# Packed loads, identities made on the chip, other engine orders, and epsilon added by an empty third group

## The chip, the cores and the metric

The kernel runs on one Trainium2 chip, on all 8 of its cores. Each core works on 256 of the 2048 tokens and holds all weights; nothing is exchanged between cores. The metric is the time in microseconds of the slowest core. The engines of a core are named as in the profile: PE (TensorE, with PEld for its weight loads), DVE (VectorE), ACT (ScalarE), POOL (GpSimd) and SP (SyncE, which here only issues DMAs).

## What is computed

One decoder layer on x of 32 sequences x 64 tokens x 128 channels, cut to what matters:

```python
def layernorm(x, eps=1e-5):
    m, v = mean(x), var(x)
    return (x - m) / sqrt(v + eps)

x = x + self_attention(layernorm(x))            # 16 heads of 8, causal, rotary on even/odd pairs
x = x + cross_attention(layernorm(x), ctx)      # 16 heads of 8, biases, rotary on halves,
                                                # distance bias per head, mask over keys
logits = layernorm(x) @ W_in.T + b_in           # 8 trees x 255 nodes
# each tree is walked from its root: right where the logit is > 0, 8 nodes are met on the way
x = x + (silu(logits) * on_the_way) @ W_out.T
```

## The kernel before

The 256 tokens of a core are two tiles (`t` = 0, 1) of 128 tokens, two sequences each. The program is written engine by engine: one block for each engine holds its calls in the order in which that engine runs them, and semaphores join the engines. So the order of the calls in the four lists is the schedule, and an engine that waits holds back all that stands behind the wait.

Layer norm of a tile is `take_stats` and `aggregate` (mean and variance), `add_eps`, all on DVE, then `invert` on POOL (power -0.5), then `norm` on DVE. `turn_x` transposes the result on PE with the identity `ident`, and ACT copies it out of PSUM into `xT` (`get_xT`).

Self attention: `project_self` makes queries, keys and their pair-swapped copies with four products. The swapped copies come from weights whose rows the host has permuted, so rotary is two multiplications by tables (`rotate_self`) and two additions (`add_k`, `add_q`). `mask_keys` makes four copies of the keys, each with one head of every four left (some on ACT, some on DVE). For each group `j` of four heads, `biases` writes the mask into a score bank (a product with a bf16 identity), `scores` adds the products, DVE takes the maximum (`find_max`) and subtracts it (`shift`), PE transposes (`turn_scores`), ACT takes exponentials (`exps`), and `attend` multiplies by the values, which carry a column of ones for the sums. `invert_sums` and `normalise` divide, `turn_o` and `project_o` follow, and `residual` adds to x. In `biases`, `scores`, `find_max`, `shift`, `turn_scores`, `exps` and `attend` the first argument is a pass: 0 and 1 are self attention of tile 0 and 1, 2 and 3 are cross attention. `row_max` is what `find_max` writes, `shifted` what `shift` writes, `prob` what `exps` writes.

Cross attention has the same stages with `cross_queries` and `cross_swapped`; its keys come from the context (`cross_keys`, `get_cross_keys` on ACT, rotary and masks on POOL), its values by `cross_values` and `get_cross_values` (into `v_cross`), which use the bank `turn_bank[1]` and so stand behind the last exponentials of self attention.

The trees: `logits`, `decide` (on DVE), `silu` (on ACT), `counts` (on PE, which node is on the way), `pick` (DVE), `out_product` (PE), 16 units in a pipeline, then `add_y` and the store.

`keep_clock` multiplies ones into a bank that nobody reads, where PE would have nothing to do.

All loads are issued by SP in one list, 19 before: the first tile of x, the self attention weights (256 KB), the second tile, `ident`, `self_mask` (bf16 identity and causal mask), `rope`, `w_v`, and so on.

## Time and profile before

| | |
|---|---|
| median of 2 runs | 64.13 us (63.2 and 65.06) |
| the profiled execution's own time | 60.81 us |
| its span, slowest core (4) | 59.0 us |
| spans of the 8 cores | 58.6, 55.7, 55.8, 58.8, 59.0, 56.4, 58.8, 56.0 us |
| granted TensorE clock, core 4 | 0.971 |
| busy in core 4 | PE 52.2, DVE 36.9, ACT 26.1, POOL 12.2 us |

The span runs from the first to the last instruction of a core. The execution's time has 1.8 us more around the span of the slowest core. The profiled execution was quicker than either timed run. In each row of a timeline stands where an instruction (or a merged group of them) starts, how long it takes, and in brackets how long its engine had been idle before and what ended that.

### The profile page before, as it was taken

How to read it: one execution, taken by the hardware profiler on the slowest of the kernel's cores; microseconds unless marked ns; L12 is line 12 of the kernel's file. 1: busy time of each engine (PE TensorE's matmuls, PEld its weight loads, DVE VectorE, ACT ScalarE, POOL GpSimd, SP SyncE). 2: the span in 40 equal slices, each digit the busy share in tenths (PEclk: the TensorE clock that was granted, in tenths of full speed). 3: DMA queues.
4: the chain of work that ended last, by engine and by line, in shares of the span. 5: the costliest groups of instructions: out<-in, count | busy, mean ns of one | idle time of the engine just before them, and what ended most of it. 6: DMA issues, size and time to landing. Idle time of an engine off the chain costs nothing.

```text
span 59.0 us, 1381 instructions; the slowest of 8 cores (55.7 to 59.0 us)
## 1 busy us (share of the span) xinstructions
PE 52.2 (88%) x467; PEld 38.1 (65%) x467; DVE 36.9 (63%) x119; ACT 26.1 (44%) x81; POOL 12.2 (21%) x28
## 2 busy tenths in 40 slices
PE   4999069999599999999489999999999999999930
PEld 1331039893164838876177564778999999999910
DVE  0240042939999578448997399626999486759510
ACT  5300010652975332434363022589976675476100
POOL 6530054003378940330330000300011000000000
PEclk9999996569999999999999999999999999999999
DMA  0367999979987100000000000000000000010001
GB/s 0 50 22 185 291 330 240 134 197 294 287 301 301 56 11 0 6 0 0 11 0 0 6 0 0 0 0 0 11 0 0 0 0 0 0 44 0 0 11 44
DMA packets 2902, 4.18 MB, mean 71 GB/s; under 512 B 784, under 2 KB 2192, under 8 KB 2640
## 3 DMA queue, kind: packets, MB, share of 16 engines
q1 hardware_dynamic: 2896, 4.10, 26.7%
q8 instruction: 4, 0.07, 0.5%
q14 instruction: 2, 0.02, 0.1%
HBM read 3.97 MB, written 0.13 MB: 69 GB/s over the span
## 4 chain that ended last, share of the span: by engine, by line
PE 72%; DMA 10%; DVE 9%; SPq 3%; issue 1%; DVEq 0%
PE stream L391 12%; DMA self_mask<-in_self_mask 10%; PE score L366 9%; PE stream L325 9%; PE turn L308 7%; PE score L290 7%; PE turn L226 6%; PE turn L366 4%; PE score L382 2%; PE stream L338 2%; PE score L263 2%; PE score L268 2%; DVE row_max L717 2%; DVE qkT L681 2%; PE stream L219 2%; PE stream L333 1%
## 5 line engine op out<-in xcount | busy, mean ns | idle before, releaser
L562 ACT ACTIVATE prob<-turn 128x256 f32<-128x256 f32 x16 | 5.7, 383 | 7.1 <-PE turn L308 7.0
L872 POOL TENSOR_TENSOR rstd<-var_eps,half 128x1 f32<-128x1 f32 x6 | 3.3, 552 | 24.3 <-DVE var_eps L654 24.3
L391 PE MATMUL stream<-w_out,pick_r 128*128 128x128 f32 x64 | 8.3, 275 | 0.0
L583 ACT ACTIVATE act_r<-score,b_in 128x128 f32<-128x128 f32 x22 | 6.9, 367 | 2.4 <-DVE dec_r L743 2.3
L391 PEld LDWEIGHTS stream<-w_out,pick_r 128*128 128x128 f32 x64 | 7.7, 192 | 0.0
L214 PE MATMUL score<-const-bfloat16-1.0 128*128 128x512 bf16 x15 | 6.4, 578 | 0.8 <-PEq L1033 0.8
L717 DVE TENSOR_REDUCE row_max<-score 128x4 f32<-128x256 f32 x16 | 6.4, 416 | 0.7 <-PE score L290 0.7
L366 PE MATMUL score<-xT,w_in 128*128 128x128 f32 x44 | 6.8, 281 | 0.0
L308 PE MATMUL turn<-ident,shifted 128*128 128x128 f32 x32 | 5.9, 287 | 0.8 <-DVE shifted L721 0.8
L721 DVE TENSOR_TENSOR shifted<-score,row_max 128x256 f32<-128x256 f32 x16 | 6.4, 418 | 0.1
L523 ACT COPY xT<-stream 128x128 f32<-128x128 f32 x6 | 1.6, 266 | 11.0 <-PE stream L219 11.0
L366 PEld LDWEIGHTS score<-xT,w_in 128*128 128x128 f32 x44 | 5.7, 191 | 0.2
L308 PEld LDWEIGHTS turn<-ident,shifted 128*128 128x128 f32 x32 | 3.4, 141 | 2.9 <-DVE shifted L721 2.0
L646 DVE BATCH_NORM_STATS2 stats<-x 128x6 f32<-128x128 f32 x6 | 1.7, 288 | 5.6 <-DMA x<-in_x 5.5
L756 DVE SCALAR_TENSOR_TENSOR pick_r<-score,act_r 128x256 f32<-128x256 f32 x12 | 4.9, 414 | 0.4 <-PE score L382 0.3
L743 DVE TENSOR_SCALAR dec_r<-score,b_in 127x128 bf16<-127x128 f32 x11 | 3.8, 349 | 1.4 <-PE score L366 1.0
L214 PEld LDWEIGHTS score<-const-bfloat16-1.0 128*128 128x128 bf16 x15 | 2.0, 137 | 3.5 <-issue 3.5
L583 ACT ACTIVATE act_r<-turn,b_in 128x128 f32<-128x128 f32 x10 | 3.2, 371 | 1.7 <-DVE dec_r L743 1.6
L658 DVE TENSOR_SCALAR xn<-x,mean_var,rstd 128x128 f32<-128x128 f32 x6 | 2.3, 384 | 2.4 <-POOL rstd L872 2.3
L226 PE MATMUL turn<-xT,w_proj 128*128 128x128 f32 x16 | 3.4, 385 | 0.0
L219 PE MATMUL stream<-ident,xn 128*128 128x128 f32 x6 | 1.9, 321 | 1.7 <-DMA ident<-in_ident 1.6
L290 PE MATMUL score<-kT_self,qkT 32*64 32x256 f32 x32 | 3.3, 400 | 0.0
(80 smaller groups left out, 86.2 us busy)
## 6 DMA issues: line engine op xcount, KB each, us to landing
w_in<-in_w_in SPq DMA_DIRECT2D x1, 1024.0 KB, 9.0
w_out<-in_w_out SPq DMA_DIRECT2D x1, 1024.0 KB, 10.6
w_proj<-in_w_proj SPq DMA_DIRECT2D x2, 256.0 KB, 5.2
rope<-in_rope SPq DMA_DIRECT2D x1, 258.0 KB, 6.0
cross_bias<-in_cross_bias SPq DMA_DIRECT2D x1, 160.0 KB, 3.9
x<-in_x SPq DMA_DIRECT2D x2, 64.0 KB, 3.7
w_v<-in_w_v SPq DMA_DIRECT2D x1, 128.0 KB, 5.9
ctxT<-in_ctx SPq DMA_DIRECT2D x1, 128.0 KB, 5.7
```

The lines of the kernel that those rows point to most:

```text
L214: mm(bank_[:, :], ones[:, 0:P], ones, start=True, stop=True, skip_group_check=True)
L226: last = mm(turn_bank[t][:, n * P:(n + 1) * P], w_proj[:, SELF, n, :], xT[:, t, :], start=True, stop=True)
L290: last = mm(score_bank[j][at, 0:CT], q, k, start=False, stop=True, skip_group_check=True)
L308: last = turn(turn_bank[j % 2][:, m * P:(m + 1) * P], shifted[:, g % T, j, m * P:(m + 1) * P], ident[:, :])
L325: last = mm(product[t][S * b:S * b + S, pair * w:(pair + 1) * w], prob[:, t, j, c:c + S], v[:, 2 * t + b, pair, :, :].rearrange("p a e -> ...
L366: last = mm(logit_bank[n % BANKS][:, u * P:(u + 1) * P], w_in[:, n0:n0 + P], xT[:, t, :], start=True, stop=True)
L391: last = mm(projected[t], pick_r[:, n % RING, u * P:(u + 1) * P], w_out[:, 2 * k + u, :], start=k + u == 0, stop=k == TREES - 1 and u == 1)
L562: activation(prob[:, g % T, j, :], turn_bank[j % 2][:, 0:CT], ACT.Exp).then_inc(exp_done, 1)
L583: last = activation(act_r[:, n % RING, u * P:(u + 1) * P], logit_bank[n % BANKS][:, u * P:(u + 1) * P], ACT.Silu, bias=b_in[:, n % TREES, ...
L717: nc.vector.reduce_max(row_max[:, g % T, j, :], scores_of(j), AX_X).then_inc(max_done, 1)
L721: tt(shifted[:, g % T, j, :].rearrange("p (i k) -> p i k", k=S), scores_of(j), row_max[:, g % T, j, :].unsqueeze(2).to_broadcast([P, GH, S ...
L756: stt(out=halves(pick_r[:, n % RING, :]), in0=got, scalar=0.0, in1=halves(act_r[:, n % RING, :]), op0=ALU.is_equal, op1=ALU.mult).then_inc ...
```

## The change

1. Loads are packed: 11 in place of 19 ahead of the stores. `first` (194 KB) holds the self attention weights for queries and keys, its rotary tables and the head mask; `second` the value weights and the causal mask; `third` (394 KB) the context and all of cross attention's weights, tables and biases; `fourth` the output weights. Rotary tables are no longer held twice; the scale of the scores moves into the head mask.
2. The two identities are made on POOL (`affine_select`), not loaded.
3. The pair-swapped weights are no longer loaded: ACT copies them within SBUF for self attention (`swap_self`, two strided copies, now first in its list), POOL for cross attention (`swap_cross`).
4. Epsilon: the statistics get a third, empty group whose second moment is set once to 128 x 1e-5 (`set_eps`), so that `aggregate` gives the variance with epsilon; `add_eps` is gone and `invert` waits for `aggregate`.
5. `get_cross_values` copies the tiles apart, 8 copies of 64x64 in place of 4 of 64x128, and signals after each tile.
6. `set_mask` moves from DVE to POOL, and `spread_mask` behind `add_cross_keys`.
7. The orders of PE, ACT, DVE and POOL are rewritten.

```diff
-WARM_UP = 12
-AFTER_SCORES = 5
+WARM_UP = 11
...
+            sp.dma_start(x[:, 0, :], io["x"][0:P]).then_inc(x_in[0], 16)
+            sp.dma_start(first[:, :], io["first"]).then_inc(first_in, 16)
+            sp.dma_start(x[:, 1, :], io["x"][P:CT]).then_inc(x_in[1], 16)
+            sp.dma_start(second[:, :], io["second"]).then_inc(second_in, 16)
+            sp.dma_start(third[:, :], io["third"]).then_inc(third_in, 16)
+            sp.dma_start(fourth[:, :, :], io["fourth"]).then_inc(fourth_in, 16)
...
             def turn_x(layer, t):
                 pe.wait_ge(xn_done[t], layer + 1)
-                pe.wait_ge(ident_in, 16)
+                pe.wait_ge(ident_made, 1)
...
+            def project_self_swapped(t):
+                pe.wait_ge(self_swapped, 1)
+                for n in range(2):
+                    last = mm(turn_bank[t][:, CT + n * P:CT + (n + 1) * P], w_swap[:, SELF, n, :], xT[:, t, :],
+                              start=True, stop=True)
+                last.then_inc(qk_ready[t], 1)
...
+            def swap_self():
+                act.wait_ge(first_in, 16)
+                for side in range(2):
+                    last = copy(pairs_of(w_swap[:, SELF])[:, :, side], pairs_of(w_qk[SELF])[:, :, 1 - side])
+                last.then_inc(self_swapped, 1)
...
             def get_cross_values():
                 act.wait_ge(pool_init, 8)
                 act.wait_ge(vc_ready, 1)
-                for a in range(2):
-                    for b in range(2):
-                        last = get_values(v_cross, a, b, 0, T, turn_bank[1][:, 0:CT])
-                last.then_inc(vc_got, 1)
+                for t in range(T):
+                    for a in range(2):
+                        for b in range(2):
+                            last = get_values(v_cross, a, b, 2 * t, 1, turn_bank[1][:, t * P:(t + 1) * P])
+                    last.then_inc(vc_got, 1)
...
-            def add_eps(layer, t):
-                dve.wait_ge(mean_done[t], layer + 1)
-                ts(var_eps[:, t:t + 1], mean_var[:, t, 1:2], EPS, None, ALU.add).then_inc(eps_added[t], 1)
+            def set_eps():
+                nc.vector.memset(stats[:, :, 6:8], 0.0).then_inc(eps_set, 1)
+                nc.vector.memset(stats[:, :, 8:9], D * EPS).then_inc(eps_set, 1)
...
             def invert(layer, t):
-                pool.wait_ge(eps_added[t], layer + 1)
-                tt(rstd[:, t:t + 1], var_eps[:, t:t + 1], half[:, :], ALU.pow).then_inc(rstd_done[t], 1)
+                pool.wait_ge(mean_done[t], layer + 1)
+                tt(rstd[:, t:t + 1], mean_var[:, t, 1:2], half[:, :], ALU.pow).then_inc(rstd_done[t], 1)
...
+            def swap_cross():
+                pool.wait_ge(third_in, 16)
+                for side in range(2):
+                    last = nc.gpsimd.tensor_copy(halves_of(w_swap[:, CROSS])[:, :, side], halves_of(w_qk[CROSS])[:, :, 1 - side])
+                last.then_inc(cross_swapped_w, 1)
...
+            for made in (ident, ident16):
+                nc.gpsimd.affine_select(out=made[:, :], in_=nc.const_aps.tensor(1.0, [P, P], F32), pattern=[[-1, P]],
+                                        base=0, channel_multiplier=1, compare_op=ALU.is_equal, fill=0.0).then_inc(ident_made, 1)
```

**Where the orders move.** PE at the start, before: the warm-up, the first transpose, the four mask products (L263), the projection of tile 0 (L226, four products), the transpose of tile 1, its values (L233), the projection of tile 1, the cross keys (L242).

```order
L214 MATMUL score<-const-bfloat16-1.0 128x512 x12
L219 MATMUL stream<-ident,xn 128x128
L214 MATMUL score<-const-bfloat16-1.0 128x512
L263 MATMUL score<-self_mask 128x256 x4
L226 MATMUL turn<-xT,w_proj 128x128 x4
L219 MATMUL stream<-ident,xn 128x128
L233 MATMUL stream<-w_v,xT 128x128
L226 MATMUL turn<-xT,w_proj 128x128 x4
L242 MATMUL turn<-ctxT,w_proj 128x256 x2
```

After:

```order
L210 MATMUL score<-const-bfloat16-1.0 128x512 x11
L215 MATMUL stream<-ident,xn 128x128
L210 MATMUL score<-const-bfloat16-1.0 128x512
L222 MATMUL turn<-xT,first 128x128 x2
L228 MATMUL turn<-xT,w_swap 128x128 x2
L215 MATMUL stream<-ident,xn 128x128
L263 MATMUL score<-second,ident 128x256 x4
L235 MATMUL stream<-second,xT 128x128
L222 MATMUL turn<-xT,first 128x128 x2
L228 MATMUL turn<-xT,w_swap 128x128 x2
L243 MATMUL turn<-third 128x256
L243 MATMUL turn<-third,w_swap 128x256
```

The projection (L222 with the loaded weights, L228 with the swapped ones) now stands ahead of the mask products, which stand behind the transpose of tile 1.

ACT between self and cross attention, before: the last exponentials of self attention, `get_xT(CROSS, 0)`, `get_oT(SELF, 1)`, the cross values, `get_xT(CROSS, 1)`, the first exponentials of cross attention.

```order
L562 ACTIVATE prob<-turn 128x256 x3
L523 COPY xT<-stream 128x128
L567 COPY oT<-stream 128x128
L528 COPY v_cross<-turn 64x2x8x8 x4
L523 COPY xT<-stream 128x128
L562 ACTIVATE prob<-turn 128x256 x4
```

After:

```order
L571 ACTIVATE prob<-turn 128x256 x3
L536 COPY v_cross<-turn 64x8x8 x8
L521 COPY xT<-stream 128x128
L576 COPY oT<-stream 128x128
L571 ACTIVATE prob<-turn 128x256
L521 COPY xT<-stream 128x128
L571 ACTIVATE prob<-turn 128x256 x4
```

The copies of the cross values, now eight, stand ahead of `get_xT(CROSS, 0)`.

DVE from cross attention of tile 1 to the trees, before: the residual of tile 0 (L639), the last two `find_max` (L717) and `shift` (L721) with its statistics woven in, `norm(FFN, 0)` (L658), then the sums of tile 1 (L729), `normalise` (L733) and the first `decide` (L743).

```order
L639 TENSOR_TENSOR x<-stream,x 128x128
L717 TENSOR_REDUCE row_max<-score 128x4
L646 BN_STATS stats<-x 128x6
L721 TENSOR_TENSOR shifted<-score,row_max 128x256
L650 BN_AGGR mean_var<-stats 128x2
L717 TENSOR_REDUCE row_max<-score 128x4
L654 TENSOR_SCALAR var_eps<-mean_var 128x1
L721 TENSOR_TENSOR shifted<-score,row_max 128x256
L658 TENSOR_SCALAR xn<-x,mean_var,rstd 128x128
L729 RECIPROCAL inv_sum<-stream 128x16
L733 TENSOR_TENSOR o<-stream,inv_sum 128x128
L743 TENSOR_SCALAR dec_r<-score,b_in 127x128 x2
```

After (`find_max` is L724, `shift` L728):

```order
L724 TENSOR_REDUCE row_max<-score 128x4
L728 TENSOR_TENSOR shifted<-score,row_max 128x256
L724 TENSOR_REDUCE row_max<-score 128x4
L728 TENSOR_TENSOR shifted<-score,row_max 128x256
L649 TENSOR_TENSOR x<-stream,x 128x128
L656 BN_STATS stats<-x 128x6
L661 BN_AGGR mean_var<-stats 128x2
L736 RECIPROCAL inv_sum<-stream 128x16
L670 TENSOR_SCALAR xn<-x,mean_var,rstd 128x128
L740 TENSOR_TENSOR o<-stream,inv_sum 128x128
L750 TENSOR_SCALAR dec_r<-score,tree 127x128 x2
```

The residual of tile 0 and its statistics stand behind the last `shift`, and `norm(FFN, 0)` (L670) behind the reciprocals of tile 1's sums (L736).

## Rows read from the trace of the kernel before

**Rows 1.** The spans and granted clocks of all cores: one fast and the slowest

```profile
core 1: 55.7 us, clock 1.000
...
core 4: 59.0 us, clock 0.971
```

**Rows 2.** The chain of waits of core 4: start, length, what

```profile
2.58 5.77 DMA self_mask<-in_self_mask
...
56.55 0.29 DVE x L761
```

**Rows 3.** Timeline, core 4: start, length, engine, line, operation, idle before

```profile
0.77 5.28 PE L214 MATMUL score<-const-bfloat16-1.0 128*128 128x512 bf16 x12 [0.77 <-PEq L1033]
...
1.17 0.42 SPq L180 DMA_DIRECT2D w_proj<-in_w_proj  x1
...
1.98 0.36 POOL L909 MEMSET v_self<- 64x32 f32 x2
...
3.45 0.55 POOL L872 TENSOR_TENSOR rstd<-var_eps,half 128x1 f32<-128x1 f32 x1 [1.11 <-DVE var_eps L654]
...
7.30 0.29 DVE L646 BATCH_NORM_STATS2 stats<-x 128x6 f32<-128x128 f32 x1 [2.92 <-DMA x<-in_x]
...
7.61 0.30 PE L219 MATMUL stream<-ident,xn 128*128 128x128 f32 x1 [1.56 <-DMA ident<-in_ident]
...
8.40 0.61 PE L263 MATMUL score<-self_mask 128*128 128x256 bf16 x4 [0.27 <-DMA self_mask<-in_self_mask]
...
8.67 0.57 DVE L658 TENSOR_SCALAR xn<-x,mean_var,rstd 128x128 f32<-128x128 f32 x1 [0.67 <-POOL rstd L872]
...
8.84 1.46 PE L226 MATMUL turn<-xT,w_proj 128*128 128x128 f32 x8
...
10.97 1.98 PE L226 MATMUL turn<-xT,w_proj 128*128 128x128 f32 x8
...
14.17 1.08 POOL L883 COPY bias_a<-mask_neg 64x1024 bf16<-64x1024 bf16 x1 [4.59 <-DVE mask_neg L693]
14.27 1.13 DVE L681 TENSOR_TENSOR qkT<-rot_a,rot_b 128x128 f32<-128x128 f32 x1
...
15.32 0.41 DVE L717 TENSOR_REDUCE row_max<-score 128x4 f32<-128x256 f32 x1
```

**Rows 4.** Timeline of core 1, start

```profile
6.09 0.30 PE L219 MATMUL stream<-ident,xn 128*128 128x128 f32 x1 [0.28 <-DMA ident<-in_ident]
...
12.03 0.41 DVE L717 TENSOR_REDUCE row_max<-score 128x4 f32<-128x256 f32 x1
```

**Rows 5.** Core 4, one stretch: five engines busy, granted clock, DMA, GB/s

```profile
10.00:11.00 1.00, 0.98 (x6) 0.71 (x5) 0.58 (x2) 0.27 (x1) 0.00 (x0) 0.50 1.09 154
```

**Rows 6.** Line 180's load on core 4: from its issue to its landing

```profile
DMA to landing us min/median/max: 5.7/5.7/5.7
```

**Rows 7.** The same load on core 1

```profile
DMA to landing us min/median/max: 4.3/4.3/4.3
```

**Rows 8.** The page, core 4: bandwidth in 40 slices of 1.475 us

```profile
GB/s 0 50 22 185 291 330 240 134 197 294 287 301 301 56 11 0 6 0 0 11 0 0 6 0 0 0 0 0 11 0 0 0 0 0 0 44 0 0 11 44
```

**Rows 9.** Timeline of core 4 around the queries of cross attention

```profile
23.75 0.66 ACT L562 ACTIVATE prob<-turn 128x256 f32<-128x256 f32 x2 [0.45 <-PE turn L308]
...
25.39 0.27 ACT L523 COPY xT<-stream 128x128 f32<-128x128 f32 x1 [0.98 <-PE stream L219]
...
25.81 0.45 PE L343 MATMUL stream<-xT,w_proj 128*128 128x128 f32 x2
...
26.94 0.29 DVE L710 TENSOR_TENSOR q2T<-rot_a,rot_b 128x128 f32<-128x128 f32 x1
...
27.42 1.12 ACT L528 COPY v_cross<-turn 64x128 f32<-64x128 f32 x4 [1.14 <-PE turn L252]
```

**Rows 10.** Copies of values, self attention, by shape: count, busy, mean ns

```profile
L528 ACT COPY v_self<-stream 64x64 f32<-64x64 f32 x8 | 1.7, 212 | 0.7 <-PE stream L233 0.6
```

**Rows 11.** Timeline of core 4 where the trees start

```profile
39.37 1.16 PE L366 MATMUL score<-xT,w_in 128*128 128x128 f32 x8
```

More of the change, by code:

```diff
@@ L349, in cross_swapped @@
                 pe.wait_ge(shift_done, group_no(CROSS * T + t - 1, 0))
[L350 removed]
+                mm(swapped, w_swap[:, CROSS, 0, :], xT[:, t, :], start=False, stop=True,
                    skip_group_check=True).then_inc(swapped_ready[t], 1)
@@ L450, in _ @@
             project_o(SELF, 1)
-            cross_values()
-            keep_clock(1, turn_bank[0])
             scores(2, 0)
@@ L456, in _ @@
             scores(2, 3)
+            keep_clock(2, turn_bank[0])
             turn_scores(2, 0)
+            biases(3, 0)
             turn_x(CROSS, 1)
-            biases(3, 0)
-            biases(3, 1)
+            attend(2, 0)
             turn_scores(2, 1)
@@ L616, in _ @@
             exps(3, 3)
+            load_silu()
             get_xT(FFN, 0)
-            load_silu()
+            get_oT(CROSS, 1)
             silu(0)
-            get_oT(CROSS, 1)
             silu(1)
@@ L761, in add_y @@
                 tt(x[:, t, :], projected[t], x[:, t, :], ALU.add).then_inc(y_added, 1)
+            set_eps()
             take_stats(SELF, 0)
             aggregate(SELF, 0)
-            add_eps(SELF, 0)
             norm(SELF, 0)
@@ L768, in _ @@
             aggregate(SELF, 1)
-            add_eps(SELF, 1)
             norm(SELF, 1)
@@ L795, in _ @@
             find_max(1, 3)
+            shift(1, 3)
             residual(SELF, 0)
-            shift(1, 3)
             take_stats(CROSS, 0)
             aggregate(CROSS, 0)
-            add_eps(CROSS, 0)
+            invert_sums(SELF, 1)
             norm(CROSS, 0)
-            invert_sums(SELF, 1)
             normalise(SELF, 1)
@@ L805, in _ @@
             rotate_swapped(0)
+            residual(SELF, 1)
             add_queries(0)
-            residual(SELF, 1)
             take_stats(CROSS, 1)
@@ L850, in _ @@
             pick(2)
-            add_eps(FFN, 1)
             decide(5)
```

290 lines of the change are left out of this document (143 added, 147 removed).

## The prediction, made blind

> **What bounds the kernel now.** I read the cores first, since the time is that of the slowest. They fall into two sets: four at about 55.7 to 56.4 us and four at 58.6 to 59.0 [rows 1]. Then the chain of waits of core 4: it begins with a 5.77 us wait for a load, and is PE nearly throughout afterwards, to the last `add_y` at 56.55 [rows 2]. The reader is to see that only two things can move the end: when PE's real work begins, and where the chain leaves PE.
>
> The start, by the timelines. The warm-up is over at 6.05; the first transpose waits for `ident` until 7.61, the mask products until 8.40, the projection of tile 0 starts at 8.84 [rows 3]. Core 1 is served earlier, its transpose is at 6.09 [rows 4]. PE of core 4 was idle for 1.56 us, and soon afterwards its granted clock fell to 0.50, the lower of the two levels (1.2 GHz) [rows 5]; core 1 stayed at 1.000 [rows 1]. The first `find_max` is at 15.32 in core 4 and at 12.03 in core 1 [rows 3, 4]. From there both take 43.7 us to their end (59.0 - 15.32, 55.7 - 12.03). So I cost the change in two parts: up to the first `find_max`, and behind it, counted in microseconds from it ("+9.1" is 9.1 us behind it; in core 4 of before that is 24.4).
>
> **The start.** PE no longer waits for `ident` or the masks but for `first`, and for ACT, which must first copy the swapped weights. The 256 KB in that place land 5.7 us after their issue at 1.17, at 6.87 [rows 3, 6]; in core 1 after 4.3 [rows 7]. `first` has 62 KB less. If bytes alone set the landing it would fall by 62 of 320 KB, 1.1 us; if it is a latency of the start, by nothing; at the 185 to 291 GB/s of the slices between 4.4 and 7.4 us [rows 8] by some 0.26. I take the last, it being the nearest row: 6.6 in core 4. Two strided copies of 128x128 follow on ACT; no row has one from SBUF to SBUF. A copy of that size from PSUM takes 0.27 [rows 9], exponentials of double the size 0.33 each [rows 9]: 0.54 to 0.66, I take 0.6. Then `get_xT`, 0.27. The projection of tile 0 starts at about 7.6 in place of 8.84. PE's idle gap stays as long (warm-up over at some 5.6, transpose and one `keep_clock` to 5.9, then nothing to 7.6: 1.7 us), so I expect the same fall of the clock.
>
> Behind it: this projection is done at 8.5. Tile 1: statistics to normalised took 7.30 to 9.24 [rows 3]; the load comes 0.26 earlier, and without `add_eps` some 0.2 goes: 8.8. Transpose, four mask products (0.61 [rows 3]), values: 9.9. The projection of tile 1 at the low clock 1.98 [rows 3]: 11.8. The cross keys to 12.9, scores 0.7: `find_max` at about 13.65. On the other branch rotary ends at 12.6 and the two additions at 13.2. One of them took 1.13 us in before, a like addition 0.29 [rows 9]; it stood exactly over POOL's 1.08 us mask copy [rows 3], which moves away. **Start: -1.65 us** in core 4, and by the same working -1.3 in core 1, where the addition is most of it. Bounds: -0.9 (landing not earlier, copies longer) to -2.7.
>
> POOL's own start. Two `affine_select`s and its library load now stand ahead of all. POOL was free at 2.34 and began the power at 3.45 [rows 3], so 0.9 us is free. Each select lies between 0.15 (the small memsets, half of 0.36) and 1.08 (the mask copy) [rows 3]; I take 0.4. Even at the upper end the transpose moves to about 6.5, which 7.3 (swapped weights ready) covers in core 4; core 1 would lose up to 0.8, and isn't the slowest. Nothing.
>
> `swap_cross`, two copies on POOL at about 9.3 to 10.1, falls on `add_k(0)`. If it holds that addition as the mask copy held the other, `add_k(0)` ends 0.8 later, at 10.5 to 10.7; the scores that need it aren't due before 12.9. Nothing. The mask copy falls on `find_max` and `shift`, whose large operand is in PSUM; I take no stall, at the other end 1.08 us. On this the Trainium skill ("GPSIMD Engine Reference", Key points) says that GpSimd contends with VectorE instructions that have two SBUF inputs or run in a two-port mode. By that rule the copy holds no `shift`; without it the sum would be 1.08 higher. The stalled addition of before has two SBUF inputs and agrees.
>
> The other removed `add_eps` (0.15 us each) lie behind waits that I work out below; `set_eps` runs while DVE waits for x.
>
> **Self to cross attention.** The last exponentials of self attention end at 24.41 in core 4, +9.1 [rows 9]. Before, `get_xT(CROSS, 0)` ran at 25.39 and the queries at 25.81 (+10.5); q2T was done at 27.23 (+11.9) [rows 9]. Now `get_cross_values` stands ahead, with eight copies. It can't start before PE's `cross_values`, behind the last exponentials. Pass 0 and 1 themselves become a little shorter: `exps(0, 0)` no longer waits behind `get_v(1)`, and the scores of (1, 2) and (1, 3) are issued together. By the durations of the rows I get the last exponentials at +8.7, `cross_values` ready at +9.65. Eight copies at 0.22 (0.212 mean, [rows 10]; the four larger ones took 1.12 [rows 9]): to +11.4. Then `get_xT` to +11.7, the queries at +11.75, q2T 1.5 later as before (1.42): +13.3. Behind ACT's wait stand `get_xT(CROSS, 0)` and `get_oT(SELF, 1)`; PE waits for both. **+1.4 us.** Bounds +0.6 (copies as cheap as the four before, 1.12) to +1.8.
>
> **Cross attention to the trees.** Before, the logits started at 39.37 [rows 11], 12.1 after q2T, straight behind the last `attend`. Now PE's own work between the two is some 0.7 shorter (one `keep_clock` less, fewer stalls ahead of `norm(CROSS, 1)`). But `residual(CROSS, 0)` stands behind the last `shift`, and `norm(FFN, 0)` behind `invert_sums(CROSS, 1)`, which waits for the last `attend`. After that `attend`: reciprocals 0.3, norm 0.35, transpose 0.3, `get_xT` 0.3, with semaphores 1.4 us in which PE has only filler. **+0.7 us.** Bounds 0 to +1.4. The trees are PE's alone and have the same instructions: 0.
>
> **Sum.** -1.65 + 1.4 + 0.7 = +0.45: 60.81 becomes about 61.3 us, 0.8% more. Two percent is about what a measurement of this kernel can tell from no change. The profiled execution was quicker than both timed runs (63.2, 65.06). The median of two so far apart says little on the level; I set the sum on the middle one of the three executions, 63.2: 63.2 x 61.3 / 60.81 = **63.7 us**.
>
> **The rivals.**
>
> The clock falls in the middle (slower). Between +10.1 and +15.3 PE now has a gap of 1.6 us, then two of 0.9, filled with under 2 us of work. Before, a gap of 1.56 us at the start was followed by a fall in core 4 [rows 3, 5]. For it: the same length, in all cores. Against: core 1 shows none, having no such gap, so where the limit lies isn't shown; and the work around the gap differs. Price: at the start the fall and the late load cost core 4 3.29 us against core 1 (15.32 - 12.03), of which 1.52 is the load (7.61 - 6.09): 1.77 us; 1.5 where part of the time is waits. It decides as soon as one core falls. 62.8 us by the profile, 65.3 on the level above.
> The Trainium skill ("TensorE: Matmul & The Clock Gate", Part 1) has a monitor that halves the array's clock when it has been idle; that is this rival's rule.
>
> The clock doesn't fall at the start (faster). If fewer and larger packets bring `first` some 0.5 us earlier than I take, PE's gap closes below the 1.56 us of before. Then the projection of tile 1 takes half of the 1.98 and `find_max` comes at about 11.9, -3.4 in place of -1.65: 59.5 us, 61.8 on the level. Against: the two slices ahead of 4.4 us moved 50 and 22 GB/s [rows 8], which looks like latency and not bytes.
>
> The orders pay (faster). If the waits behind the copies are taken up elsewhere, since exponentials and maxima of pass 2 no longer queue behind `get_xT(CROSS, 1)`, the middle costs +0.3 and the trees start as before: 60.81 - 1.65 + 0.3 = 59.5, 61.8 on the level. Against: ACT runs its list in order, and nothing on it can pass eight copies.
>
> Packing does not do what it says: the first load lands when it did, and the copies on ACT come on top. That is the upper end of the start's range, 62.0 us.
>
> **How the numbers follow.** Forecast with the packing rival inside it 0.42; clock falling in the middle 0.30; clock kept at the start 0.15; orders pay 0.13. The range takes in both faster cases (61.8, less 0.9 for the level) and the slower one (65.3, plus 0.9): 60.9 to 66.2. Faster by over 2% are the most part of the last two: 0.24. Slower by over 2%: the clock case (3.3%) and the upper tail of the forecast: 0.34. Within 2%: 0.42.
>
> **What would show it.** The load of `first` landing at 6.3 to 6.9 on the slow cores; PE's first projection at about 7.6; the addition at 0.29 us; the first `find_max` at 13 to 14; eight ACT copies of 0.22 ahead of `get_xT(CROSS, 0)`, with PE idle some 1.6 us; the logits 1.4 us behind the last `attend`; 45 to 46 us from the first `find_max` to the end. I am wrong if the granted clock dips in the middle, if POOL's selects take over 1 us each, or if this last distance is near 43.7.

## The result, and the profile after

The changed kernel takes 67.5 us (median of 11, 65.06 to 68.23), the kernel before 63.16 on the same chip (median of 10, 60.08 to 65.22). It is slower, and outside the range that I gave. The medians compare as 1.069; with the executions redrawn at random ("resampled" below), 95% of the ratios lie in [1.05, 1.10]. Against the quick executions of before alone, near 60.3 us, it is 1.118 [1.111, 1.125]. The profiled execution took 67.21 us.

The cores come first again [rows 1]. One with the best and one with the worst clock:

```profile
core 2: 65.5 us, clock 0.844
core 3: 60.7 us, clock 0.944
```

No core has 1.000. Over 13 executions that is so in 104 of 104 core records; of before, 190 of 312 records are over 0.99, with spans about 56.2. The low clock is the changed kernel's own. The page of core 2, the granted clock in 40 slices of 1.64 us and the bandwidth [rows 8]:

```profile
PEclk9999999999999975555559955555599999999999
...
GB/s 0 182 87 272 233 264 290 335 330 140 0 0 0 0 5 0 5 0 10 0 0 0 0 0 0 0 10 0 0 0 0 0 0 0 0 40 10 0 0 40
```

A fall is a stretch in which the granted clock is 0.50. Core 2 has two of some 10 us each, and none at the start. The start of core 2, in the columns of [rows 3]:

```profile
0.84 4.85 PE L210 MATMUL score<-const-bfloat16-1.0 128*128 128x512 bf16 x11 [0.84 <-PEq L1054]
...
0.90 0.55 POOL L928 TENSOR_SCALAR_AFFINE_SELECT ident<-const-float32-1.0 128x128 f32<-128x128 f32 x2 [0.39 <-POOLq L1054]
...
1.24 0.42 SPq L184 DMA_DIRECT2D first<-in_first  x1
...
3.59 0.51 ACT L527 COPY w_swap<-first 128x128 f32<-128x128 f32 x2 [1.51 <-DMA first<-in_first]
...
6.35 0.88 PE L222 MATMUL turn<-xT,first 128*128 128x128 f32 x4
...
7.41 0.53 POOL L921 COPY w_swap<-third 128x128 f32<-128x128 f32 x2
...
10.47 0.28 DVE L693 TENSOR_TENSOR qkT<-rot_a,rot_b 128x128 f32<-128x128 f32 x1
...
10.94 0.42 DVE L724 TENSOR_REDUCE row_max<-score 128x4 f32<-128x256 f32 x1 [0.18 <-PE score L290]
```

`first` is there 2.3 us after its issue in this core and 2.3 to 4.0 in the eight, where before it took 4.3 to 6.1. PE is never short of work until the projection at 6.35, the clock stays at full, and the first `find_max` is at 10.94 (10.9 to 11.7 in the eight) in place of 15.32 and 12.03 [rows 3, 4]. The addition that took 1.13 us now takes 0.28.

Around the queries [rows 9], ACT and PE of core 2:

```profile
20.81 0.71 PE L251 MATMUL turn<-third 128*128 128x128 f32 x4
...
21.61 1.79 ACT L536 COPY v_cross<-turn 64x64 f32<-64x64 f32 x8 [1.44 <-PE turn L251]
...
23.43 0.27 ACT L521 COPY xT<-stream 128x128 f32<-128x128 f32 x1
...
23.84 0.77 PE L343 MATMUL stream<-xT,third 128*128 128x128 f32 x2 [1.90 <-ACT xT L521]
...
25.70 0.28 DVE L717 TENSOR_TENSOR q2T<-rot_a,rot_b 128x128 f32<-128x128 f32 x1
```

PE waits 1.90 us behind the eight copies, and in core 2 the clock goes as the wait ends, at 23.8. All eight cores have this wait and fall near it, but not at the same point: by the granted clock in stretches, from 0.6 us ahead of the queries (core 5) to 2.4 us behind them (core 7). The reader is to see that the queries themselves, 0.45 us before, take 0.77. Stretches of core 2 in the columns of [rows 5]:

```profile
22.00:24.00 2.00, 0.16 (x1) 0.19 (x2) 0.00 (x0) 1.75 (x9) 0.00 (x0) 0.96 0.01 4
24.00:26.00 2.00, 1.46 (x6) 1.16 (x6) 1.20 (x5) 0.00 (x0) 0.00 (x0) 0.50 0.00 0
...
32.00:34.00 2.00, 2.00 (x17) 1.24 (x14) 0.46 (x2) 0.77 (x2) 0.00 (x0) 0.50 0.00 0
34.00:36.00 2.00, 2.00 (x27) 1.13 (x26) 1.21 (x4) 0.00 (x0) 0.00 (x0) 0.98 0.00 0
36.00:38.00 2.00, 2.00 (x13) 0.81 (x11) 1.93 (x6) 0.75 (x2) 0.00 (x0) 0.87 0.00 0
38.00:40.00 2.00, 2.00 (x16) 1.46 (x16) 0.92 (x4) 0.40 (x2) 0.00 (x0) 0.50 0.00 0
...
46.00:48.00 2.00, 2.00 (x12) 1.88 (x12) 1.02 (x4) 1.30 (x5) 0.00 (x0) 0.57 0.00 0
```

The second fall, at 37.5, comes with no idle PE ahead of it in these rows; seven of the eight cores have it, core 3 has not. The start of the trees [rows 11]:

```profile
41.05 1.26 PE L325 MATMUL stream<-v_cross,prob 128*64 128x18 f32 x16
...
42.34 0.26 DVE L736 RECIPROCAL inv_sum<-stream 128x16 f32<-128x16 f32 x1 [1.94 <-PE stream L325]
...
42.82 0.47 PE L215 MATMUL stream<-ident,xn 128*128 128x128 f32 x1 [0.52 <-DVE xn L670]
...
43.73 2.02 PE L366 MATMUL score<-xT,w_in 128*128 128x128 f32 x8
```

Against core 4 of before: first `find_max` -4.38 (10.94 - 15.32); from it to the queries 12.90 in place of 10.49, +2.41; from the queries to the logits 19.89 in place of 13.56, +6.33; from the logits to the end 21.8 in place of 19.6, +2.1. Sum +6.5, the 65.5 against 59.0.

### The profile page after: what moved, and what is told of

The parts are those of the page before. It is cut to its first block, busy times and chain, and to the rows that moved or that the text cites. A ratio compares the mean times of both kernels' runs of the same rounds, so it can differ in the third digit from the quotient of the medians.

```text
span 65.5 us, 1383 instructions; the slowest of 8 cores (60.7 to 65.5 us)
## 1 busy us (share of the span) xinstructions
PE 58.6 (89%) x463; PEld 43.3 (66%) x463; DVE 35.3 (54%) x114; ACT 27.8 (42%) x87; POOL 13.7 (21%) x33
## 4 chain that ended last, share of the span: by engine, by line
PE 88%; ACT 3%; DVE 3%; issue 2%; ACTq 0%
PE stream L391 11%; PE stream L325 10%; PE turn L308 10%; PE score L290 9%; PE score L366 9%; PE score L210 9%; PE turn L366 4%; PE stream L338 3%; ACT v_cross L536 3%; PE score L382 3%; PE score L268 2%; PE turn L222 2%; PE stream L343 2%; PE stream L215 2%; PE score L263 2%
## 5 line engine op out<-in xcount | busy, mean ns | idle before, releaser
L873 POOL TENSOR_TENSOR rstd<-mean_var,half 128x1 f32<-128x1 f32 x6 | 3.3, 556 | 29.5 <-DVE mean_var L661 29.5
L592 ACT ACTIVATE act_r<-score,tree 128x128 f32<-128x128 f32 x22 | 6.8, 367 | 4.1 <-DVE dec_r L750 4.0
L308 PE MATMUL turn<-ident,shifted 128*128 128x128 f32 x32 | 8.4, 355 | 0.0
L724 DVE TENSOR_REDUCE row_max<-score 128x4 f32<-128x256 f32 x16 | 6.5, 419 | 3.2 <-PE score L290 3.2
L728 DVE TENSOR_TENSOR shifted<-score,row_max 128x256 f32<-128x256 f32 x16 | 6.6, 418 | 0.2
L750 DVE TENSOR_SCALAR dec_r<-score,tree 127x128 bf16<-127x128 f32 x11 | 3.8, 348 | 3.5 <-PE score L366 3.5
L325 PEld LDWEIGHTS stream<-v_cross,prob 128*64 128x64 f32 x64 | 3.7, 197 | 2.1 <-issue 2.0
L290 PE MATMUL score<-kT_cross,q2T 32*64 32x256 f32 x32 | 4.1, 525 | 0.6 <-DVE q2T L717 0.6
L592 ACT ACTIVATE act_r<-turn,tree 128x128 f32<-128x128 f32 x10 | 3.1, 364 | 3.1 <-DVE dec_r L750 3.0
L325 PE MATMUL stream<-v_cross,prob 128*64 128x18 f32 x64 | 4.4, 260 | 0.0
L366 PE MATMUL turn<-xT,w_in 128*128 128x128 f32 x20 | 3.6, 308 | 0.0
L736 DVE RECIPROCAL inv_sum<-stream 128x16 f32<-128x16 f32 x4 | 1.0, 255 | 4.6 <-PE stream L325 4.6
L750 DVE TENSOR_SCALAR dec_r<-turn,tree 127x128 bf16<-127x128 f32 x5 | 1.8, 351 | 3.0 <-PE turn L366 3.0
```

Of the source, the lines that this page charges most:

```text
L290: last = mm(score_bank[j][at, 0:CT], q, k, start=False, stop=True, skip_group_check=True)
L308: last = turn(turn_bank[j % 2][:, m * P:(m + 1) * P], shifted[:, g % T, j, m * P:(m + 1) * P], ident[:, :])
L325: last = mm(product[t][S * b:S * b + S, pair * w:(pair + 1) * w], prob[:, t, j, c:c + S], v[:, 2 * t + b, pair, :, :].rearrange("p a e -> ...
L366: last = mm(logit_bank[n % BANKS][:, u * P:(u + 1) * P], w_in[:, n0:n0 + P], xT[:, t, :], start=True, stop=True)
L592: last = activation(act_r[:, n % RING, u * P:(u + 1) * P], logit_bank[n % BANKS][:, u * P:(u + 1) * P], ACT.Silu, bias=b_in[:, n % TREES, ...
L724: nc.vector.reduce_max(row_max[:, g % T, j, :], scores_of(j), AX_X).then_inc(max_done, 1)
```

## The experiments

Seventeen kernels ran, one of them twice. Since a kernel's time is that of its slowest core, one core in eight with a fall hides what the other seven do. So each experiment is read by three numbers: the median time, how many core records have a granted clock over 0.99 ("full"), and the median span of those, which is the cost of the order without the clock.

| kernel | us, median (lowest to highest) | before, same chip | full | span of full |
|---|---|---|---|---|
| changed | 67.5 (65.06-68.23) | 63.16 | 0 of 104 | none |
| copies behind (A) | 63.93 (62.99-63.94) | 63.5 | 1 of 40 | 57.6 |
| A, scores together | 62.74 (62.55-69.42) | 62.46 | 0 of 32 | none |
| A, old DVE and ACT lists | 66.35 (66.14-66.67) | 63.23 | 0 of 40 | none |
| A, one product of ones | 64.2 (62.67-65.45) | 62.39 | 16 of 48 | 57.6 |
| A, five products | 63.75 (63.57-65.78) | 63.23 | 25 of 40 | 58.4 |
| changed, seven products | 65.75 (65.47-65.89) | 63.5 | 4 of 32 | 59.1 |
| changed, ten products | 65.4 (65.25-66.37) | 62.46 | 10 of 24 | 59.7 |
| changed, old orders from pass 3 | 64.59 (61.82-64.92) | 61.81 | 0 of 40 | none |
| A, old orders from pass 3 | 61.51 (58.0-61.58) | 61.81 | 28 of 32 | 55.5 |
| old orders | 56.94 (56.57-60.55) | 63.5 | 30 of 32 | 54.8 |
| old orders, one product less | 56.96 (56.44-60.57) | 62.39 | 31 of 32 | 54.4 |
| old orders, two more | 57.41 (56.63-61.41) | 62.39 | 51 of 56 | 54.7 |
| before, eight copies ahead | 68.45 (67.22-71.08) | 63.5 | 13 of 48 | 57.9 |
| before, four copies ahead | 68.88 (67.12-70.7) | 62.46 | 16 of 48 | 57.3 |
| before, self weights apart | 61.97 (57.81-62.14) | 62.46 | 28 of 32 | 55.8 |
| changed, rows of `first` apart | 69.03 (one execution) | 61.81 | 0 of 8 | none |
| changed, `first` 256 KB | 68.41 (67.99-68.52) | 63.23 | 0 of 24 | none |

For ten products and for the self weights apart one execution each (88.18 and 154.49 us, far from the others) is left out. The kernels ran on five chips; on these the kernel before has 50 to 67% of its records full, so counts of different chips compare only where they are far apart.

**The first place: the copies.** Experiment A moves them behind, in ACT's list alone:

```diff
-            get_cross_values()
             get_xT(CROSS, 0)
             get_oT(SELF, 1)
+            get_cross_values()
```

> The changed kernel with one move undone: on ACT the eight copies of the cross values stand behind get_xT(CROSS, 0) and get_oT(SELF, 1) again. Theory (the copies ahead make PE wait some 1.9 us, and the granted clock falls after that wait): no fall behind the queries, the distance from the first find_max to the end is 44 to 46 us in place of 54.6, the time 57 to 59 us, a ratio to before of 0.91 to 0.94. Rival (the loss sits in the other reordered lists, or in the wait at the start of the trees): the clock still falls in the middle, 64 us or more.

63.93 us. The fall behind the queries is gone (PE waits 0.31 us there) and the expected time missed, because there is a second place. Core 1 and the one core without a fall:

```profile
core 1: 61.3 us, clock 0.914
...
core 4: 57.6 us, clock 1.000
```

Core 1 in stretches:

```profile
30.00:32.00 2.00, 2.00 (x27) 1.09 (x26) 1.28 (x5) 0.00 (x0) 0.00 (x0) 1.00 0.00 0
32.00:34.00 2.00, 2.00 (x15) 0.79 (x13) 1.93 (x6) 0.75 (x2) 0.00 (x0) 0.92 0.00 0
34.00:36.00 2.00, 2.00 (x21) 1.63 (x20) 1.04 (x5) 0.63 (x2) 0.00 (x0) 0.50 0.00 0
```

The fall comes at 33.7 us, where PE is shown busy throughout; in the other cores that fall it begins between 31.6 and 37.8. The next kernel keeps the wait and fills it:

```diff
             turn_o(SELF, 1)
+            keep_clock(7, turn_bank[0])
             cross_queries(0)
```

> The changed kernel with its ACT order kept and seven keep_clock products put on PE into the gap ahead of cross_queries(0). The wait for ACT stays, PE is not idle in it. Theory (it is the clock that costs, not the wait): the clock stays at full, the distance from the first find_max to the end is 45.5 to 47 us, the time 58 to 60 us. Rival (the wait and what queues behind it cost by themselves): 63 us or more, at a full clock.

65.75 us: above the rival's 63, but not at a full clock, so neither outcome came as I had put it. No core of the profile falls behind the queries any more, though they are as late as in the changed kernel (core 3: 23.71 and 23.93). 28 of 32 records still fall, in the profile between 33.1 and 35.7. Core 3 in stretches:

```profile
24.00:26.00 2.00, 1.35 (x20) 1.08 (x20) 1.44 (x7) 0.00 (x0) 0.27 (x1) 1.00 0.00 0
...
34.00:36.00 2.00, 2.00 (x16) 1.25 (x17) 1.42 (x4) 0.75 (x2) 0.00 (x0) 0.65 0.00 0
```

So the first fall comes of the wait's emptiness, not its length, and the wait costs time of its own. Dose and place in the kernel before, where `cross_values` goes ahead on PE and eight or four copies go ahead of `get_xT(CROSS, 0)` on ACT:

```diff
             attend(1, 3)
+            cross_values()
             biases(2, 1)
...
             project_o(SELF, 1)
-            cross_values()
...
+            get_cross_values()
             get_xT(CROSS, 0)
             get_oT(SELF, 1)
-            get_cross_values()
```

> The kernel before with one part of the change alone: cross_values on PE right behind the last attend of self attention, and on ACT eight copies of the values ahead of get_xT(CROSS, 0). Theory (this place alone makes the loss, by the clock): PE idle for about 1.6 us, the clock falls behind it, 5 to 8 us longer than before, ratio 1.08 to 1.12. Rival (the wait costs its own length and the clock is taken down by something else in the change): 1.4 to 1.8 us longer, ratio 1.02 to 1.03.

> The kernel before with cross_values ahead of the biases of pass 2 and its four copies (not eight) ahead of get_xT(CROSS, 0). With eight copies there the time was 68.45 us; some cores kept the clock with spans of 58.2 to 58.8, others lost it for 17 us. Theory: the gap ahead of the queries is 0.7 us shorter than with eight; the wait alone costs 1.4 to 1.8 us against before, so 62 to 64 us if the clock holds; if a gap of some 1.2 us is enough to lose it, 66 to 68. Rival (only the number of copies matters, not their place): as before, within 2%.

68.45 and 68.88 us, 5.0 and 6.4 more than before on the same chip: one part of the change, put alone into the kernel before, costs at least as much as all parts together (4.3). With eight, cores of one execution:

```profile
core 4: 65.4 us, clock 0.843
...
core 7: 58.2 us, clock 1.000
```

and core 7's queries:

```profile
25.24 0.46 PE L343 MATMUL stream<-xT,w_proj 128*128 128x128 f32 x2 [1.58 <-ACT xT L523]
```

The full cores give the wait alone: 57.3 (four) and 57.9 (eight) against before's 56.2, 1.1 and 1.7 us. The clock costs up to 11.4 us more with eight (69.3 us of span in the slowest core) and 11.6 with four (68.9), falls at the start among them; for four I had put the two outcomes at 62 to 64 and 66 to 68, and it came out above the worse.

The places are not those of the changed kernel. With eight copies four of the eight cores fall behind the queries, 1.9 to 4.0 us after them, and two of these again in pass 3. With four, where the wait is 0.91 us, one core falls behind the queries and three fall in pass 3, two of them with nothing between the start and pass 3. Core 0 with four, whose queries come at 27.12:

```profile
26.00:28.00 2.00, 1.09 (x9) 0.78 (x8) 0.39 (x2) 1.09 (x5) 0.00 (x0) 1.00 0.00 0
...
34.00:36.00 2.00, 1.90 (x31) 0.99 (x27) 1.49 (x5) 0.37 (x1) 0.00 (x0) 1.00 0.02 4
36.00:38.00 2.00, 1.64 (x8) 1.10 (x9) 1.67 (x7) 0.38 (x1) 0.00 (x0) 0.58 0.00 0
```

The lists from pass 3 on are those of before here, so pass 3 is a weak place in the old order too.

**The second place: pass 3.** The lists of PE, ACT and DVE from pass 3 on are put back to those of before, with the copies still ahead and with them behind. Of PE's list:

```diff
             scores(3, 1)
-            turn_scores(3, 0)
-            scores(3, 2)
             turn_o(CROSS, 0)
-            scores(3, 3)
+            scores(3, 2)
+            project_o(CROSS, 0)
+            turn_scores(3, 0)
+            keep_clock(1, score_bank[0])
+            scores(3, 3)
             turn_scores(3, 1)
```

> The changed kernel with the orders of before on PE, DVE and ACT from pass 3 (cross attention of tile 1) on; the eight copies stay ahead of get_xT(CROSS, 0). In the run with the copies behind the clock still fell once, at about 33.5 us, in pass 3, though PE was hardly idle there; what is new there is that all four scores(3, j) stand alone and that a keep_clock is gone. Theory (two places each take the clock down): the fall behind the queries stays, the one in pass 3 goes, and the logits start straight behind the last attend; 62 to 64 us. Rival (the second fall follows from the first): as the changed kernel, 66 to 68 us, or, if the first place alone counts, a fall in pass 3 all the same.

> Both places undone: the copies behind get_oT(SELF, 1), and the orders of before from pass 3 on; the new orders stay in passes 0 to 2. Theory: no fall at all, span 55 to 56 us, time 57 to 58 us, as the kernel with all old orders (56.94). Rival (the new orders of passes 0 to 2 cost something too): 59 us or more.

64.59 and 61.51 us. With the copies ahead every core of the profile falls once, behind the queries, and not in pass 3. The profiled execution is one of the two quick ones, though: in the other three one or two cores take 62.6 to 63.1 us at 0.864 or 0.865, where the slowest core of the profile takes 60.1 at 0.915, and where they fell is not known. With both undone 28 of 32 stay full, at 55.5. I had expected 57 to 58 us and only one of four executions had it (58.0); in the others one or two cores fell, the one in the profile at 32.1, in pass 3. Then the orders of PE, DVE and ACT go back, with the packed loads, the identities, epsilon and PE's list up to the first `scores(0, 0)` kept. Of ACT's list:

```diff
-            get_cross_values()
             get_xT(CROSS, 0)
             get_oT(SELF, 1)
-            exps(2, 0)
+            get_cross_values()
             get_xT(CROSS, 1)
+            exps(2, 0)
```

> The changed kernel's loads, identities, swapped weights, epsilon and PE start, with the orders of before on PE (from scores(0, 0) on), ACT and DVE. If the loads give what the changed kernel's trace shows at its start (first find_max at 10.9 to 11.7 us) and the orders lose it: span 54.5 to 56 us, time 56.5 to 58 us, ratio 0.89 to 0.92. If the packed loads or the additions to POOL and ACT cost something later: 60 us or more.

56.94 us, 0.897 of before by medians, resampled [0.88, 0.97]. All eight cores of its profile are like this one:

```profile
core 1: 54.8 us, clock 1.000
```

What in pass 3 does it? Six kernels ask, in five steps. First, a lone `scores` call takes 0.65 us and uses a 32*64 tile, and A has them one by one:

```diff
-            scores(3, 0)
             attend(2, 2)
             attend(2, 3)
+            scores(3, 0)
             scores(3, 1)
-            turn_scores(3, 0)
             scores(3, 2)
-            turn_o(CROSS, 0)
             scores(3, 3)
+            turn_scores(3, 0)
+            turn_o(CROSS, 0)
             turn_scores(3, 1)
```

> The changed kernel with the cross values' copies behind get_oT(SELF, 1) (as in the first experiment, 63.93 us) and one edit in PE's list: the four scores of pass 3 stand together behind attend(2, 3), in place of one by one between transposes and attends. In the trace of the first experiment a lone scores call (tile 32*64) holds PE for 0.65 us, and four of them together take 1.16. Theory (thin work in pass 3 lets the clock fall): the fall at 33.7 us is gone in most cores, time 58 to 61 us. Rival (the fall follows from the waits for residual and norm at the start of the trees, which this does not touch): the fall stays, at 33 to 38 us, time 63 to 64.

62.74 us, all 32 records fallen, in the profile at 32 to 34 us: that theory fell. Second, the change had dropped one product of ones in pass 3. It is put back into A, and taken from the old orders:

```diff
             turn_scores(3, 0)
+            keep_clock(1, score_bank[0])
             scores(3, 2)
```

> The kernel of the first experiment (the changed kernel, copies of the cross values behind get_oT(SELF, 1); 63.93 us, every core but one with a fall of the clock at about 33 us) with one product of ones behind turn_scores(3, 0), where the kernel before has one and the change took it away. Theory (that product held the clock): no fall in most cores, spans 57.6 to 58 as the one core without a fall had, time 60 to 61 us. Rival (the new order of pass 3 as a whole does it): the fall stays, time 63 to 64.

> The kernel with the new loads, identities, epsilon and start but the old orders (56.94 us, clock 1.000 in all cores) without its one product of ones ahead of scores(3, 3). Theory (that product held the clock): falls at 32 to 36 us in several cores, time 60 to 62 us. Rival (the order holds it, the product is idle filling): 56.5 to 57.2 us.

With the one product 16 of 48 records are full in place of 1 of 40; its loss from the old orders does nothing (31 of 32). So it helps A in part and isn't what the old order lives on. Core 1 of the former, full:

```profile
35.54 0.41 PE L325 MATMUL stream<-v_cross,prob 128*64 128x18 f32 x8 [0.22 <-ACT prob L572]
...
36.48 0.33 PE L215 MATMUL stream<-ident,xn 128*128 128x128 f32 x1 [0.52 <-DVE xn L671]
...
37.21 1.02 PE L366 MATMUL score<-xT,w_in 128*128 128x128 f32 x7
```

Third, DVE's and ACT's lists from pass 3 on are those of before and PE's is the changed one:

```diff
-            find_max(3, 0)
-            shift(3, 0)
             invert_sums(CROSS, 0)
             normalise(CROSS, 0)
+            find_max(3, 0)
             find_max(3, 1)
+            shift(3, 0)
             shift(3, 1)
+            residual(CROSS, 0)
             find_max(3, 2)
...
             shift(3, 3)
-            residual(CROSS, 0)
...
```

> The kernel of the first experiment (the changed kernel, copies behind) with DVE's and ACT's lists of before from pass 3 on (residual(CROSS, 0) behind shift(3, 2), norm(FFN, 0) ahead of the last sums, exps(3, 0) behind its neighbours, decide and silu in the old order), PE's list as changed. Theory A (DVE's late residual and norm cost the 1.9 us by which a core at full clock in the first experiment, 57.6, is longer than with all old orders from pass 3 on, 55.7): cores without a fall end at 55.7 to 56.5. Theory B (PE's own list, which transposes for the trees only behind the last attend, costs them): 57 to 57.6. For the fall: if it follows from PE's list it stays at about 33 us in most cores and the time is 62 to 63.5; if from DVE's and ACT's, most cores keep 1.00 and the time is 57.5 to 60.

66.35 us, no core full, outside every time that I had given. The falls begin at 31.6 to 34.4, where I had put them if they followed from PE's list; but the kernel has new waits as well, since lists made for different orders wait for each other. PE of core 1 now stands in pass 3:

```profile
32.41 0.44 PE L308 MATMUL turn<-ident,shifted 128*128 128x128 f32 x2 [1.10 <-DVE shifted L728]
```

Fourth and fifth, products of ones at more places: A with five (one ahead of `cross_queries(0)`, three in pass 3, one ahead of `turn_x(FFN, 0)`), the changed kernel with ten (seven ahead of the queries, the same three in pass 3):

```diff
             turn_scores(3, 0)
+            keep_clock(1, score_bank[0])
             scores(3, 2)
             turn_o(CROSS, 0)
+            keep_clock(1, score_bank[0])
             scores(3, 3)
+            keep_clock(1, score_bank[0])
             turn_scores(3, 1)
```

> The kernel of the first experiment with five products of ones more: one ahead of cross_queries(0), three in pass 3 (behind turn_scores(3, 0), turn_o(CROSS, 0) and scores(3, 3)), one ahead of turn_x(FFN, 0). One product gave 16 of 48 cores a clock of 1.00 throughout, none gave 1 of 40. Theory (each product makes the fall less likely): over three quarters of the cores at 1.00 with spans of 57.6 to 58.2, time 60 to 62 us while a core of the eight still falls. Rival (products do not hold it, the difference of 1 and 16 is chance of the executions): half or more of the cores fall, time 63 to 65.

> The changed kernel with nothing but products of ones added to PE's list: seven keep_clock products ahead of cross_queries(0), and one each behind turn_scores(3, 0), turn_o(CROSS, 0) and scores(3, 3), where the clock fell in pass 3 with seven products at the first place alone. No wait of the order is taken away. Theory (the lost time is the clock's, and it falls where PE's real work is thin): no fall behind the queries and none in pass 3, granted clock 1.00 in most cores; spans 58 to 60.5, time 60 to 62 us: that is the kernel of old orders (56.9) plus the 2.5 us that the wait for the eight copies cost in cores without a fall, plus up to 1 us for late residual and norm. Rival (the order's waits cost it, and the clock falls for another cause): it stays at 64 to 66 us, since products of ones add to PE's work.

Five: 25 of 40 full, a core of the eight falls in every execution, 63.75 us. Ten: 10 of 24 full, 65.4 us. Fewer cores stay full than I had expected, and both expected times missed. With five I had allowed for one fallen core, but at 60 to 62 us: it takes 61.9 us of span beside 58.3, which is 3.6 us. The spans of the full cores are near what was expected (57.9 to 58.8 for 57.6 to 58.2, and 59.5 to 60.1 within 58 to 60.5). Core 2 with ten, which shows the changed order at a full clock, from PE's queries:

```profile
24.17 0.46 PE L343 MATMUL stream<-xT,third 128*128 128x128 f32 x2 [0.36 <-ACT xT L525]
```

and its span:

```profile
core 2: 60.1 us, clock 1.000
```

Last, two more products at the wait of 0.81 us for the first `shift` of pass 2, in the old orders:

```diff
             scores(2, 3)
+            keep_clock(2, turn_bank[0])
             turn_scores(2, 0)
```

> The kernel with the new loads, identities, epsilon and start but the old orders, with two more products of ones behind scores(2, 3), where PE waits 0.81 us for the first shift of pass 2. With the old orders alone one execution of four had two cores with a fall (60.55 us against 56.6 to 57.0). Theory: the products are free there (0.61 us of work in a wait of 0.81), median 56.8 to 57.2 us, and no core falls in any execution. Rival: the fall of single cores has nothing to do with this wait and comes as often as before, one execution in four at 60 to 61.

57.41 us, 51 of 56 full, three of seven executions with a fallen core (60.8 to 61.4) where the old orders alone had one of four: no help shown. What the rare falls of the old orders come from is still open. No order tried here beats the old ones.

**The load at the start.** Three kernels: the weights of before as a tensor of their own; the changed kernel with `first` in rows 4096 B apart; with `first` padded to 256 KB.

```diff
-            sp.dma_start(w_proj[:, SELF], io["w_proj"][:, SELF])
+            sp.dma_start(w_proj[:, SELF], io["w_self"])
...
-            sp.dma_start(first[:, :], io["first"])
+            sp.dma_start(first[:, :], io["first"][:, 0:FIRST])
...
-            sp.dma_start(first[:, :], io["first"])
+            sp.dma_start(first_[:, :], io["first"])
```

> The kernel before with one edit: the 256 KB of self attention weights lie in a DRAM tensor of their own, rows of 2 KB end to end, in place of 2 KB out of each 4 KB. For the question why the first load of the changed kernel landed 2.3 to 4.0 us after its issue and not 4.3 to 6.1. If the layout in DRAM does it, this load lands in 2.5 to 4 us. If the bytes, or the number of loads queued behind it, do it: 4.3 to 6 us as before.

> The kernel before with the self attention weights of w_proj as a tensor of their own in DRAM (the same 256 KB, each partition's 2 KB end to end), nothing else changed, now timed in rounds. One execution took 57.92 us, with a landing of these weights after 2.7 to 4.4 us in place of 4.3 to 6.1. Theory (the landing of the first load, and with it the fall of the clock at the start, is where the old start lost its time and its spread): median 57.5 to 59.5 us, spread under 2 us, ratio to before 0.92 to 0.96. Rival (the one execution was a lucky one of the kernel before's own spread, 59.1 to 64.9): median 61 to 63.5, ratio near 1.

> The changed kernel with the rows of first 4096 B apart in DRAM (padded tensor), the same 1552 B of each loaded. If the layout in DRAM does it: first lands in 4.3 to 6 us. If not: 2.3 to 4.0 as in the changed kernel.

> The changed kernel with `first` padded with zeros to 256 KB, the size of the old self attention weights, rows end to end. Theory (bytes set the landing): it lands 0.3 to 1.1 us later than the 2.3 to 4.0 us of the changed kernel. Rival (what stands around it in the queues sets it, not its bytes): it lands as in the changed kernel, within 0.2 us in the median of the cores.

The landing of the first weights in the eight cores, us: before 4.3 to 6.1, and in the two kernels with copies ahead, which have its loads, 4.1 to 5.4 and 4.2 to 6.1; end to end in DRAM 2.7 to 4.4 and 2.6 to 4.3; changed 2.3 to 4.0; rows apart 2.7 to 4.0; 256 KB 2.8 to 4.5, with a median of 4.1 against 3.75. So 62 KB are worth some 0.35 us, little beside the spread. Laying the same 256 KB end to end takes 1.2 to 1.5 us off the median, yet rows of 1.5 KB at the same distance cost nothing. Why, is open. None of the 16 cores of the two profiles falls at the start, where four of eight do in before. Yet the medians (57.92 from one execution, then 61.97) are not under before's (0.99, resampled [0.93, 1.02]): 28 of 32 records are full, but in three of the four executions one or two cores fall and set the time, the one in the profile at 32.4 us, in pass 3. My expected 57.5 to 59.5 us missed.

## Why the prediction was wrong

**What bounds the kernel: right.** Start plus PE chain. I compared the two speeds of core and took the clock for a matter of the start alone, since before showed it only there in its profile.

**The start: right in direction, too small.** Predicted -1.65 for core 4 and -1.3 for core 1; measured -4.4 and -1.1 (12.03 to 10.93). The term that was mis-sized is the landing: 6.6 taken, 3.5 to 5.2 came (1.24 + 2.3 to 4.0). With it the gap on PE closed, and the fall at the start was gone, which was the rival "the clock doesn't fall at the start", there at -3.4. The copies by ACT took 0.51 for 0.6 taken, the stalled addition 0.28 for 0.29.

**POOL: right.** Two selects took 0.55 together for 0.8 taken (the small memset that I used as a bound is 0.18, not 0.15, and POOL was free for 1.11 us ahead of the power, not 0.9; neither changes the term); `swap_cross` 0.53 and nobody waited. The mask copy, 1.03 us at 14.07, ran over a `find_max` of 0.43 and two `shift`s of 0.75 together, as long as those without it (0.41 each, overlapping). The Trainium skill ("GPSIMD Engine Reference", Key points) names as contending with GpSimd the VectorE instructions with two SBUF inputs or in a 2-port mode. `find_max` has no input in SBUF and `shift` has one of two there, and the trace agrees.

**Self to cross: too small.** Eight copies took 1.79 for 1.76 taken. But the last exponentials ended at +9.23, not +8.7: passes 0 and 1 did not get shorter. `cross_values` was done at +10.6, not +9.65, as it stands behind the last `attend` of pass 1. Queries at +12.9 for +11.75 taken. By the full cores: copies 1.7 (11.3 with them behind, 13.0 ahead), passes 0 to 2 another 0.8 (10.5 to 11.3). About half of that is not the order's: with the old orders behind the new start it is 10.9 in seven of eight cores. Together +2.5 in place of +1.4.

**Cross to the trees: the wait right, the rest not.** The logits came 1.42 us behind the last `attend` (42.31 to 43.73), 1.4 predicted; at a full clock it is 1.26 (35.95 to 37.21 in A with one product). But PE's work ahead of it was not 0.7 shorter. In the full core of A (core 4) queries to logits took 15.15 us against 13.56, +1.6 in place of +0.7 (one product more makes it 15.35):

```profile
22.35 0.46 PE L343 MATMUL stream<-xT,third 128*128 128x128 f32 x2 [0.31 <-ACT xT L521]
...
37.50 1.13 PE L366 MATMUL score<-xT,w_in 128*128 128x128 f32 x8
```

The trees took 20.1 in place of 19.6, +0.5 in place of 0.

**The step that failed: the clock in the middle.** The forecast let it hold; it fell in every core of every execution, which was one of the signs of being wrong that I had given. The rival of that name had the first fall and its place (1.90 us of wait for 1.6). Its price, 1.5 us, was that of one short fall. The low level is half of the full clock, so by the mean granted clocks core 4 of before is there for (1 - 0.971) x 59.0 x 2 = 3.4 us, core 2 of the changed kernel for (1 - 0.844) x 65.5 x 2 = 20.4 us, and I saw no second place at all. The clock costs 65.5 - 59.1 = 6.4 us here, by the full cores with seven products, which only fill the wait. At a full clock the sum would have been 55.7 - 1.1 + 2.5 + 1.6 + 0.5 = 59.2 us of span for core 1, which those full cores show (59.0 to 59.4). With 1.8 us around the span that is some 61.0 us of time, an estimate. That it lies so near my sum of 61.3 is luck: in core 4 the start gave 2.7 us more than I took, and the terms behind it cost 2.5 us more. So the change has two halves: loads, identities, epsilon and start give 10%, the orders lose 59.1 - 54.8 = 4.3 us at a full clock and 6.4 by the clock.

What decides the second fall is not settled. With the copies behind, the old lists of all three engines from pass 3 on take the full records from 1 of 40 to 28 of 32; the old lists of DVE and ACT alone do not (0 of 40), and PE's alone was not tried. The fall comes rarer with products of ones, and it is no matter of the lone `scores` or of the one dropped product alone. It isn't bound to the new lists either: the kernel before with copies ahead falls in pass 3 in five of the 16 profiled cores.

## What to carry to other kernels

Before work is put ahead of PE's next input, ask whether PE has anything to do meanwhile: in the kernel before, waits of 0.9 and 1.6 us cost 1.1 and 1.7 us by their length, and more than that by the clock. On eight cores count the cores with a full clock, not only the median time; an order that keeps 25 of 40 still has a fallen core in every execution. Change loads and orders apart, since here a gain of 10% was hidden under a loss of 19 (67.5 against 56.94).

## What the runs showed of the chip that I had not expected

The granted clock falls in some executions and cores and not in others of the same program: with the kernel before and eight copies ahead, 13 of 48 records are full and the rest go down to 0.82. It also falls with PE shown busy in every microsecond (experiment A, 30 to 34 us). The Trainium skill ("TensorE: Matmul & The Clock Gate", "A second HAM failure mode: psum-queue depth-cycling") has a kernel whose clock goes up and down because PE pauses for moments between groups of products; pass 3 would be such a place, but the rows don't show the pauses, and the kernel with scores together, which has longer ones (0.94 us in core 2), fell at the same time.

A fall that has begun lasts from 3.4 us (core 0 of the changed kernel, its first) to 20.4 us (core 1 with eight copies ahead, 26.8 to 47.2) in the profiles, also where PE has work again at once (core 2 of the changed kernel, 23.8 to 34.0 us and 37.5 to 47.7).
